# Attention 0's scores shared anew between GpSimd, VectorE and TensorE, and attention 1's output projection run by input chunk

## The chip, the cores and the metric

One Trainium2 chip, all 8 NeuronCores, each running the same program on its own 2 of 16 images. The metric is the device time of the slowest core in microseconds. A profile records one execution; the page and the traces below are of its slowest core.

## The reference, cut to what matters

Each image becomes 38 tokens of 256 numbers (36 patches, two class tokens), so a core holds T = 76 tokens. Two blocks follow. Attention 0 works over heads, not over tokens: within each token, 8 heads of queries meet 8 heads of keys, in two halves of 16 dimensions.

```python
def _sdpa_over_heads(q, k, v):
    scores = jnp.einsum('bsnd,bsmd->bsnm', q, k) / HEAD_DIM ** 0.25
    aw = jax.nn.softmax(scores, axis=-1)
    return jnp.einsum('bsnm,bsme->bsne', aw, v)
...
attn1 = _sdpa_over_heads(q1, k1, v)
attn2 = _sdpa_over_heads(q2, k2, v)
a = attn1 - lam * attn2          # then an RMS norm over each head, and @ Wo
```

Attention 1 is a causal attention over the 38 tokens with 16 heads of 16, ended by an output projection. Then comes a feed-forward with a router that picks one of 4 experts a token (argmax of the router's logits), and a last LayerNorm:

```python
h = h + _L0_attn_ref(_layernorm(h), ...)
h = h + _L0_ffn_ref(_layernorm(h), ...)
h = h + _L1_attn_ref(_layernorm(h), ...)      # ends in the output projection o_w
h = h + _L1_ffn_ref(_layernorm(h), ...)
```

## The kernel before

The program is one straight line for each engine, written out by hand, with semaphores between them: `wait(name, n)` holds an engine until event `name` has been counted n times. There are no loops over tiles of tokens: all 76 tokens of a core are one tile. `step(...)` on an engine waits for the end of the instruction just issued. On TensorE an f32 matmul is two passes of the array, and `keep_warm(n)` issues n bf16 matmuls of no use that keep the engine busy. All DMA issues stand on SP's queue, but for one small one on ScalarE's; none stands in the places of the change.

Attention 0, scores. Queries and keys of half 0 have their columns ordered dimension by dimension, those of half 1 head by head. They come out of TensorE in PSUM (`query0`, `key0`, `query1`, `key1`); ScalarE copies keys and query0 to SBUF (`qk0`, `k1`), which GpSimd needs since it reads SBUF only.

- Half 0: for each of D0 = 16 dimensions the 8 x 8 products of heads go to `prod0`. VectorE makes dimensions 10 to 15 in one instruction (L832), GpSimd 0 to 9 in two of 5 (L1075). TensorE sums the 16 dimensions into PSUM by multiplying each with the identity, 16 matmuls (L380), those of VectorE's first, then GpSimd's as they come; `sum0_done` tells of the end.
- Half 1: VectorE makes all 8 x 8 x 16 = 1024 products in `prod1` (L838) and sums them over the 16 dimensions (L840).
- Then VectorE takes the maxima (L845) and subtracts them (L846), ScalarE takes the exponential (L683), VectorE mixes the halves (L848 to L852, `amix_ready`), and VectorE and GpSimd make the products with the values (L859, L1085), which TensorE sums (L408).

GpSimd goes on from `prod0` to a sum in the feed-forward's weights `wf` (L1080, `wf_summed`), whose row means ScalarE takes (L654) after the exponential. TensorE goes on from the sum to the values' projection (L363).

Attention 1, end. The mixed values `on` are turned in two chunks of 128 columns (L530); ScalarE copies each to `aT1` (L740, `ot_copied`). The output projection has E = 256 inputs in EC = 2 chunks c and 256 outputs in 2 halves j. It goes by half: for each j both input chunks. The mean of the result is added in `bank[7]` by `add_mean` (L319), again a matmul for each chunk. VectorE adds the residual half by half (`hc3T`, L954), ScalarE squares each (L744), TensorE takes the router's logits (L541) and the variance (L545), chunk by chunk in turns, and four products of the feed-forward's first part (L553). The reciprocal root of the variance goes by VectorE (L962), GpSimd (L1043) and TensorE (L326) and is needed before the feed-forward's matmuls (L612).

Of the kernel before, what the change touches and what calls it, by code (L numbers as in the profile page):

```python
# [18 lines left out]
ALU = mybir.AluOpType  # L19
ACT = mybir.ActivationFunctionType  # L20
AX = mybir.AxisListType.X

CORES = 8
P = 128
# [6 lines left out]
T = GB * S  # L31
# [5 lines left out]
EC = E // P  # L37
H0, D0 = 8, 16
# [24 lines left out]
U_FIRST = 4  # L63
WARM = 256
NV = 5
POOL_DIMS, DIMS_A_STEP = 10, 5

CONSTS = {"ident": P, "lam": 4 * D0, "lnwb": 2, "hmask": HR, "vmask": KT * D1,
          "vones": KT, "causal": S, "rowsel": P, "blk": H0 // EC, "bo": EC, "beta": EC,
# [3 lines left out]
def tower_kernel(nc, embed, rows_sel, const, wqkv, w0, wl1, wr, b1, w1, wo2, gamma, out):  # L73
    with ExitStack() as ctx:
        def sb(name, shape, dt=F32):
            return ctx.enter_context(nc.sbuf_tensor(name, shape, dt))
# [14 lines left out]
        for name, width in CONSTS.items():  # L91
# [9 lines left out]
        wq1, wk1, wv1, wo1 = (wl1_sb[:, i] for i in range(4))  # L101
# [23 lines left out]
        nm_o1 = sb("nm_o1", [P, EC])  # L125
# [4 lines left out]
        attnT, hc1T, xn1T, hc2T, aT1 = (wide[:, i * EC:(i + 1) * EC, :] for i in range(5))  # L130
# [13 lines left out]

        qk0 = sb("qk0", [P, E])
        k1 = sb("k1", [P, P])
        prod0 = sb("prod0", [P, D0, H0, H0])
        prod1 = sb("prod1", [P, H0, H0, D0])
        mx0 = sb("mx0", [P, 2, H0])
# [84 lines left out]
            q1_done k1_done q1_copied hc2_repeated km_ready v1_done v1_copied vb0_ready vb1_ready vb_ones keysel_ready s1_done s1_sub p1_ready pt_done pt_act pt_dve  # L234
            pv_done on_ready ot_done ot_copied wo1_done hc3_ready sq3_ready var3_done var3_ready rstd3_ready
            r3b_done b1_ready logit_done oh_ready oh_rows_ready ohb_done ohb_ready unpicked_done b1_done up_b1_ready b1_tok_ready ohT_done ohT_ready xn3_ready xm_ready up_done ff_ready
            mean_done xbo_ready y_done h3b_ready h3_turned h3_rows_ready y_ready key0_done query0_done key1_done query1_done eps_set std1_ready std2_ready std4_ready mean4_ready""".split()
        ev = {n: sem(n) for n in names}


# [1 line left out]
        s0 = psum[0:T, 5:7, 0:H0 * H0]  # L242
# [5 lines left out]
        wo1_out = bank[5][:, 0:TP], bank[1][:, 0:TP]  # L248
# [39 lines left out]
        def _(pe):  # L288
            mm = nc.tensor.matmul

            def wait(name, n=1):
                pe.wait_ge(ev[name], n)

            def keep_warm(n, started=True, o=bank[7][:, WARM:2 * WARM]):

                for _ in range(n):  # L300
                    mm(o, still[:, :].to_broadcast([P, P]), still[:, :].to_broadcast([P, WARM]), start=not started, stop=not started,  # L301
                       skip_group_check=True)

            def turned_product(dst, w, x, js=range(EC), ready=None):

                for j in js:
                    for c in range(EC):
                        if ready:
                            wait(ready, c + 1)
                        last = mm(dst[j], w[:, c, j * P:(j + 1) * P], x[:, c, :], start=(c == 0), stop=(c == EC - 1))  # L310
                return last
# [1 line left out]
            def halves(bank_):  # L313
                return [bank_[:, j * TP:(j + 1) * TP] for j in range(EC)]

            def add_mean(neg_row_means, x, stop=False):

                for c in range(EC):
                    last = mm(bank[7][:, 0:TP], neg_row_means[:, c:c + 1].to_broadcast([P, P]), x(c),  # L319
                              start=False, stop=(stop and c == EC - 1))  # L320
                return last
# [15 lines left out]
            for c in range(PC):  # L337
                if c in TOK_LOADS:
                    pe.wait_ge(d_embed[TOK_LOADS.index(c)], 16)
                for j in range(EC):  # L340
                    last = mm(h0[j], patches_sb[:, c, :], tok_w_sb[:, c, j * P:(j + 1) * P], start=(c == 0), stop=(c == PC - 1))  # L341
# [29 lines left out]
            project(query1, 1, slice(0, P)).then_inc(ev["query1_done"], 1)  # L371


            dims = [*range(POOL_DIMS, D0), *range(POOL_DIMS)]
            for k, d in enumerate(dims):
                if d == POOL_DIMS:
                    wait("prod0_dve")
                elif d < POOL_DIMS and d % DIMS_A_STEP == 0:
                    wait("prod0_pool", d // DIMS_A_STEP + 1)
                last = mm(s0[:, 0], ident[0:T, 0:T], prod0[0:T, d].rearrange("p n m -> p (n m)"), start=(k == 0),  # L380
                          stop=(k == D0 - 1))
            last.then_inc(ev["sum0_done"], 1)

            pe.wait_ge(d_qkv[2], 16)
# [26 lines left out]
            n = H0 // EC  # L411
# [116 lines left out]
            for c in range(EC):  # L528
                wait("on_ready", c + 1)
                nc.tensor.transpose(mixed_turned[c], on_flat[:, c * P:(c + 1) * P], ident[:, :]).then_inc(ev["ot_done"], 1)  # L530
            keep_warm(2)
            wait("wo1_ready")
            for j in range(EC):
                turned_product(wo1_out, wo1, aT1, js=(j,), ready="ot_copied").then_inc(ev["wo1_done"], 1)
            add_mean(nm_o1, lambda c: aT1[:, c, :], stop=True).then_inc(ev["mean_done"], 1)


            pe.wait_ge(d_small, 16)
# [228 lines left out]
        def _(dve):  # L767
# [15 lines left out]
            def step(ins):  # L783

                need(mark(ins))
# [21 lines left out]
            for c in range(EC):  # L807
# [27 lines left out]
            wait("query1_done")  # L835
            q = query1.rearrange("p (n d) -> p n d", n=H0)
            k = k1[0:T, :].rearrange("p (n d) -> p n d", n=H0)
            step(tt(prod1[0:T], q.unsqueeze(2).to_broadcast([T, H0, H0, D0]),  # L838
                    k.unsqueeze(1).to_broadcast([T, H0, H0, D0]), ALU.mult))
            step(red(s0[:, 1].rearrange("p (n m) -> p n m", n=H0), prod1[0:T], AX, ALU.add))  # L840


            scores = s0.rearrange("p i (n m) -> p i n m", n=H0)
# [13 lines left out]
            for m0, m1 in ((0, 2), (2, 4), (4, NV)):  # L857
                n = m1 - m0
# [169 lines left out]
        def _(pool):  # L1028
# [3 lines left out]
            def wait(name, n=1):  # L1032
                pool.wait_ge(ev[name], n)

            def step(ins):

                count[0] += 1
                ins.then_inc(s_pool, 1)
                pool.wait_ge(s_pool, count[0])
# [36 lines left out]
                   k[:, d].unsqueeze(2).to_broadcast([T, DIMS_A_STEP, H0, H0]), ALU.mult).then_inc(ev["prod0_pool"], 1)  # L1076


            pool.wait_ge(d_w0, 16)
            tt(wf[:, :, :], wf[:, :, :], disha.unsqueeze(1).to_broadcast([P, EC, E]), ALU.add).then_inc(ev["wf_summed"], 1)  # L1080

# [113 lines left out]
```

## Time and profile before

| what | us |
|---|---|
| median of 3 runs | 62.9 (62.5 to 63.33) |
| profiled execution | 63.14 |
| its span, slowest core | 61.3 |
| spans of the 8 cores | 59.9 to 61.3 |
| TensorE busy in the span | 53.5 (87%) |
| VectorE busy | 27.3 (45%) |
| ScalarE busy | 22.7 (37%) |
| GpSimd busy | 12.7 (21%) |

The span runs from the first to the last instruction of a core; the execution's time is 1.84 us longer. Busy shares are of the whole span and say little of one stage. PE is TensorE's matmuls, PEld its weight loads, DVE VectorE, ACT ScalarE, POOL GpSimd. A row of the timeline merges neighbouring instructions of one line.

### The profile page before, as it was taken

To read this page: it belongs to the slowest core of one execution; us is meant where nothing else is said; L and a number is where in the kernel's file an instruction comes from. 1 tells how busy PE (TensorE), PEld (TensorE's weight loads), DVE (VectorE), ACT (ScalarE), POOL (GpSimd) and SP (SyncE) were. 2 spreads that over 40 slices of the span, in tenths; PEclk is the share of its full clock that TensorE was granted. 3 is DMA by queue.
4 is the path that set the end of the run, shared out by engine and by line. 5 is a ranking of instruction groups with operands and counts; after the bars stand their busy time and mean duration, and the time that the engine had idled before them with its cause. 6 is when DMAs were issued, how large, how long until landed. Compare 5 with 4: busy or idle time off the path is not lost.

```text
span 61.3 us, 1251 instructions; the slowest of 8 cores (59.9 to 61.3 us)
## 1 busy us (share of the span) xinstructions
PE 53.5 (87%) x480; PEld 47.2 (77%) x480; DVE 27.3 (45%) x97; ACT 22.7 (37%) x64; POOL 12.7 (21%) x37
## 2 busy tenths in 40 slices
PE   4999359898999799999999999999999999999400
PEld 3786339588896677879868869999999999999300
DVE  1000004949969624156979753689511511000650
ACT  2600000457479453337919233902610110132900
POOL 6920007639408960000004000300000000000000
PEclk9999999999999999999999999999999999999999
DMA  0799999998999999899951000000000000000001
GB/s 0 219 236 220 257 296 320 312 315 298 245 326 305 396 353 337 300 342 332 348 215 49 0 0 0 0 0 11 0 0 0 0 0 0 0 11 0 0 0 54
DMA packets 2550, 9.34 MB, mean 152 GB/s; under 512 B 452, under 2 KB 880, under 8 KB 1776
## 3 DMA queue, kind: packets, MB, share of 16 engines
q1 hardware_dynamic: 2480, 9.19, 48.1%
q8 instruction: 4, 0.07, 0.4%
q10 hardware_dynamic: 64, 0.06, 0.3%
q14 instruction: 2, 0.02, 0.1%
HBM read 9.17 MB, written 0.08 MB: 151 GB/s over the span
## 4 chain that ended last, share of the span: by engine, by line
PE 64%; DVE 14%; DMA 12%; ACT 2%; issue 2%; SPq 1%; DVEq 0%; ACTq 0%
PE psum L612 20%; DMA embed_sb<-in_embed 12%; PE psum L310 8%; PE psum L579 5%; PE psum L301 4%; PE psum L553 3%; PE psum L466 3%; PE psum L319 3%; PE psum L408 2%; DVE prod L838 2%; DVE psum L840 2%; PE psum L326 2%; PE psum L341 2%; PE psum L363 2%; SPq L267 1%
## 5 line engine op out<-in xcount | busy, mean ns | idle before, releaser
L612 PE MATMUL psum<-wide,w_sb 128*128 128x128 f32 (+1 forms) x112 | 14.6, 270 | 0.0
L612 PEld LDWEIGHTS psum<-wide,w_sb 128*128 128x128 f32 x112 | 14.0, 192 | 0.0
L301 PE MATMUL psum<-still 128*128 128x256 bf16 x50 | 8.2, 311 | 0.9 <-POOL still L1045 0.9
L301 PEld LDWEIGHTS psum<-still 128*128 128x128 bf16 x50 | 5.5, 115 | 2.0 <-POOL still L1045 0.9
L579 PE MATMUL psum<-wo_sb,wide 128*76 128x128 f32 x32 | 5.9, 274 | 0.0
L341 PE MATMUL psum<-embed_sb 128*76 128x128 f32 x24 | 3.2, 278 | 1.9 <-DMA embed_sb<-in_embed 1.9
L804 DVE BATCH_NORM_STATS2 stats<-psum 76x6 f32<-76x128 f32 x2 | 0.5, 295 | 8.8 <-PE psum L341 8.8
L341 PEld LDWEIGHTS psum<-embed_sb 128*76 128x76 f32 x24 | 2.6, 147 | 2.3 <-DMA embed_sb<-in_embed 2.3
L758 ACT ACTIVATE wide<-up_b 128x76 f32<-128x76 f32 x6 | 1.5, 264 | 7.0 <-DVE up_b L988 7.0
L988 DVE TENSOR_TENSOR up_b<-psum,b_tok 128x76 f32<-128x76 f32 x5 | 1.2, 238 | 6.4 <-PE psum L612 6.1
L669 ACT ACTIVATE hc0T<-psum 128x76 f32<-128x76 f32 x2 | 0.4, 233 | 9.0 <-PE psum L354 9.0
L310 PE MATMUL psum<-wide,wl_sb 128*128 128x128 f32 x24 | 3.6, 284 | 0.0
L579 PEld LDWEIGHTS psum<-wo_sb,wide 128*76 128x76 f32 x32 | 3.5, 148 | 0.0
L363 PE MATMUL psum<-wqkv_sb,hc0T 128*76 128x128 f32 (+1 forms) x20 | 3.0, 296 | 0.2 <-ACT hc0T L669 0.2
L310 PEld LDWEIGHTS psum<-wide,wl_sb 128*128 128x128 f32 x24 | 3.1, 191 | 0.1
L1012 DVE BATCH_NORM_STATS2 stats<-psum 76x6 f32<-76x128 f32 x2 | 0.5, 295 | 5.2 <-PE psum L579 5.2
L1104 POOL TENSOR_TENSOR vb<-v,const_sb 114x240 f32<-114x240 f32 x1 | 0.6, 617 | 10.2 <-ACT v L730 10.2
L310 PE MATMUL psum<-wide,w_sb 128*128 128x128 f32 x16 | 2.6, 295 | 0.0
L363 PEld LDWEIGHTS psum<-wqkv_sb,hc0T 128*76 128x76 f32 x20 | 2.2, 147 | 0.5 <-issue 0.3
L380 PEld LDWEIGHTS psum<-prod,const_sb 76*76 76x76 f32 x32 | 2.3, 148 | 0.4 <-DVE prod L832 0.4
L380 PE MATMUL psum<-prod,const_sb 76*76 76x64 f32 x32 | 2.4, 234 | 0.2 <-DVE prod L832 0.2
L1043 POOL TENSOR_TENSOR rstd<-var,expo 76x2 f32<-76x2 f32 (+1 forms) x2 | 1.3, 662 | 5.8 <-DVE var L962 5.3
(198 smaller groups left out, 101.5 us busy)
## 6 DMA issues: line engine op xcount, KB each, us to landing
w_sb<-in_w SPq DMA_DIRECT2D x4, 1024.0 KB, 18.6
wl_sb<-in_wl SPq DMA_DIRECT2D x1, 1024.0 KB, 10.6
wo_sb<-in_wo SPq DMA_DIRECT2D x1, 1024.0 KB, 14.7
embed_sb<-in_embed SPq DMA_DIRECT2D x3, 332.0 KB, 6.0
wqkv_sb<-in_wqkv SPq DMA_DIRECT2D x3, 256.0 KB, 6.1
w_sb<-in_w SPq DMA_DIRECT2D x1, 640.0 KB, 8.3
const_sb<-in_const SPq DMA_DIRECT2D x1, 217.5 KB, 5.7
out<-y SPq DMA_DIRECT2D x1, 80.0 KB, 1.7
```

Source lines behind the costliest of these rows:

```text
L301: mm(o, still[:, :].to_broadcast([P, P]), still[:, :].to_broadcast([P, WARM]), start=not started, stop=not started, skip_group_check=True)
L310: last = mm(dst[j], w[:, c, j * P:(j + 1) * P], x[:, c, :], start=(c == 0), stop=(c == EC - 1))
L319: last = mm(bank[7][:, 0:TP], neg_row_means[:, c:c + 1].to_broadcast([P, P]), x(c), start=False, stop=(stop and c == EC - 1))
L341: last = mm(h0[j], patches_sb[:, c, :], tok_w_sb[:, c, j * P:(j + 1) * P], start=(c == 0), stop=(c == PC - 1))
L363: last = mm(o, hc0T[:, c, :], wqkv_sb[:, i, c, cols], start=(c == 0), stop=(c == EC - 1))
L380: last = mm(s0[:, 0], ident[0:T, 0:T], prod0[0:T, d].rearrange("p n m -> p (n m)"), start=(k == 0), stop=(k == D0 - 1))
L466: last = mm(value_rows[b], keys, wv1[:, c, :], start=(c == 0), stop=(c == EC - 1))
L553: last = mm(unpicked[:, e, :], w1_sb[:, 0, c * NX + e, :], hc3T[:, c, :], start=(c == 0), stop=(c == EC - 1))
L579: last = mm(y_out[c], hT[:, f, 0:T], wo2_sb[:, f, c * P:(c + 1) * P], start=(f == 1), stop=(f == FC - 1), skip_group_check=True)
L612: last = mm(o[:, 0:n], w1_sb[:, f, c * NX + e, :], xm[:, e, c, 0:n], start=(k == 0), stop=(k == NX * EC - 1), skip_group_check=True)
L758: fn(hT[:, f, 0:T], x, ACT.Gelu).then_inc(ev["ff_ready"], 1)
L1043: return tt(dst, x, exponents, ALU.pow)
```

## The change

Attention 0, half 0: when its ten dimensions are there, GpSimd adds dimensions 7 and 8 onto 5 and 6 (`pairs_ready`), so that TensorE sums 14 slices instead of 16, in the order 10 to 15, 0 to 4, 9, then 5 and 6. Half 1: VectorE first copies the queries of the last two heads out of PSUM to `q1_last`; GpSimd then makes these two heads' products (`prod1_pool`), VectorE those of the other six; VectorE sums the six, waits for GpSimd, and sums the two. GpSimd's sum in `wf` comes behind all this.

Attention 1: the output projection goes by input chunk, and the mean's matmul of chunk 0 stands between the two chunks; the two warm matmuls ahead of it are gone.

```diff
+POOL_DIMS, DIMS_A_STEP, PAIRS = 10, 5, 2
+POOL_HEADS = 2
...
@@ TensorE, sum of prod0
-            dims = [*range(POOL_DIMS, D0), *range(POOL_DIMS)]
+            paired = range(DIMS_A_STEP, DIMS_A_STEP + PAIRS)
+            dims = [*range(POOL_DIMS, D0), *range(DIMS_A_STEP), *range(DIMS_A_STEP + 2 * PAIRS, POOL_DIMS), *paired]
             for k, d in enumerate(dims):
                 if d == POOL_DIMS:
                     wait("prod0_dve")
-                elif d < POOL_DIMS and d % DIMS_A_STEP == 0:
-                    wait("prod0_pool", d // DIMS_A_STEP + 1)
+                elif d == 0:
+                    wait("prod0_pool", 1)
+                elif d == DIMS_A_STEP + 2 * PAIRS:
+                    wait("prod0_pool", 2)
+                elif d == DIMS_A_STEP:
+                    wait("pairs_ready")
...
@@ TensorE, output projection of attention 1
-            keep_warm(2)
             wait("wo1_ready")
-            for j in range(EC):
-                turned_product(wo1_out, wo1, aT1, js=(j,), ready="ot_copied").then_inc(ev["wo1_done"], 1)
-            add_mean(nm_o1, lambda c: aT1[:, c, :], stop=True).then_inc(ev["mean_done"], 1)
+            for c in range(EC):
+                wait("ot_copied", c + 1)
+                for j in range(EC):
+                    last = mm(wo1_out[j], wo1[:, c, j * P:(j + 1) * P], aT1[:, c, :], start=(c == 0), stop=(c == EC - 1))
+                    if c == EC - 1:
+                        last.then_inc(ev["wo1_done"], 1)
+                if c == 0:
+                    add_mean(nm_o1, lambda c: aT1[:, c, :], chunks_=(0,))
+            add_mean(nm_o1, lambda c: aT1[:, c, :], chunks_=(1,), stop=True).then_inc(ev["mean_done"], 1)
...
@@ VectorE, second half of the scores
+            n = H0 - POOL_HEADS
+            nc.vector.tensor_copy(q1_last[0:T], q[:, n:H0]).then_inc(ev["q1_last_ready"], 1)
-            step(tt(prod1[0:T], q.unsqueeze(2).to_broadcast([T, H0, H0, D0]),
-                    k.unsqueeze(1).to_broadcast([T, H0, H0, D0]), ALU.mult))
-            step(red(s0[:, 1].rearrange("p (n m) -> p n m", n=H0), prod1[0:T], AX, ALU.add))
+            step(tt(prod1[0:T, 0:n], q[:, 0:n].unsqueeze(2).to_broadcast([T, n, H0, D0]),
+                    k.unsqueeze(1).to_broadcast([T, n, H0, D0]), ALU.mult))
+            red(s0[:, 1, 0:n * H0].rearrange("p (n m) -> p n m", n=n), prod1[0:T, 0:n], AX, ALU.add)
+            wait("prod1_pool")
+            step(red(s0[:, 1, n * H0:].rearrange("p (n m) -> p n m", n=POOL_HEADS), prod1[0:T, n:H0], AX, ALU.add))
...
@@ GpSimd, behind its two multiplies for prod0
+            a, b, c = (DIMS_A_STEP + i * PAIRS for i in range(3))
+            wait("prod0_pool", 2)
+            tt(prod0[0:T, a:b], prod0[0:T, a:b], prod0[0:T, b:c], ALU.add).then_inc(ev["pairs_ready"], 1)
+            wait("q1_last_ready")
+            wait("k1_copied")
+            n = H0 - POOL_HEADS
+            tt(prod1[0:T, n:H0], q1_last[0:T].unsqueeze(2).to_broadcast([T, POOL_HEADS, H0, D0]),
+               k1[0:T, :].rearrange("p (m d) -> p m d", m=H0).unsqueeze(1).to_broadcast([T, POOL_HEADS, H0, D0]),
+               ALU.mult).then_inc(ev["prod1_pool"], 1)
```

`add_mean` gets the argument `chunks_` (both chunks unless given).

## Rows read from the trace of the kernel before

**Rows 1.** The page: granted TensorE clock in 40 slices, in tenths.
```profile
PEclk9999999999999999999999999999999999999999
```

**Rows 2.** Chain of waits in attention 0: start us, us, engine and line.
```profile
13.91 1.23 DVE prod L838
15.17 1.22 DVE psum L840
...
16.46 0.30 DVE mx L845
```

**Rows 3.** The same chain, the feed-forward's first and last matmuls.
```profile
41.15 1.79 PE psum L612 x16
...
56.94 0.23 PE psum L579 x2
```

**Rows 4.** Timeline of attention 0's scores: start us, us, engine, line.
```profile
13.32 1.43 POOL L1075 TENSOR_TENSOR prod<-qk 76x320 f32<-76x320 f32 x2 [1.08 <-ACT qk L675]
13.96 2.40 PE L380 MATMUL psum<-prod,const_sb 76*76 76x64 f32 x32 [0.15 <-DVE prod L832]
14.71 1.27 POOL L1080 TENSOR_TENSOR w_sb<-w_sb 128x512 f32<-128x512 f32 x1
17.58 0.41 ACT L654 ACTIVATE junk<-w_sb 128x256 f32<-128x256 f32 x1
```

**Rows 5.** Groups by form, GpSimd and VectorE: xcount | busy us, mean ns | idle before.
```profile
L1085 POOL TENSOR_TENSOR prodv<-amix,v 76x256 f32<-76x256 f32 x3 | 1.8, 626 | 2.6 <-DVE amix L852 2.6
L1075 POOL TENSOR_TENSOR prod<-qk 76x320 f32<-76x320 f32 x2 | 1.4, 733 | 1.1 <-ACT qk L675 1.1
L859 DVE TENSOR_TENSOR prodv<-psum,amix 76x512 f32<-76x512 f32 x2 | 1.3, 682 | 0.0
L859 DVE TENSOR_TENSOR prodv<-psum,amix 76x256 f32<-76x256 f32 x1 | 0.4, 410 | 0.0
```

**Rows 6.** Timeline of VectorE: three products in a row (512, 512, 256), a small read of PSUM.
```profile
18.57 1.62 DVE L859 TENSOR_TENSOR prodv<-psum,amix 76x512 f32<-76x512 f32 x3
...
33.39 0.22 DVE L933 TENSOR_SCALAR vb<-psum,vscale 38x16 f32<-38x16 f32 x1
```

**Rows 7.** Timeline of attention 1's output projection, residual, squares, router.
```profile
36.03 0.23 ACT L740 ACTIVATE wide<-psum 128x76 f32<-128x76 f32 x1 [1.53 <-PE psum L530]
36.28 0.38 PE L301 MATMUL psum<-still 128*128 128x256 bf16 x2
36.48 0.23 ACT L740 ACTIVATE wide<-psum 128x76 f32<-128x76 f32 x1 [0.21 <-PE psum L530]
36.50 1.20 PE L310 MATMUL psum<-wide,wl_sb 128*128 128x128 f32 x8
37.29 0.24 DVE L954 TENSOR_TENSOR hc3T<-psum,wide 128x76 f32<-128x76 f32 x1 [1.23 <-PE psum L310]
37.54 0.61 PE L319 MATMUL psum<-wide,nm_o 128*128 128x128 f32 x4
37.56 0.27 ACT L744 ACTIVATE sq<-hc3T 128x76 f32<-128x76 f32 x1 [0.85 <-DVE hc3T L954]
37.74 0.24 DVE L954 TENSOR_TENSOR hc3T<-psum,wide 128x76 f32<-128x76 f32 x1 [0.21 <-PE psum L310]
38.01 0.27 ACT L744 ACTIVATE sq<-hc3T 128x76 f32<-128x76 f32 x1 [0.18 <-DVE hc3T L954]
38.08 0.28 PE L545 MATMUL psum<-mean_col,sq 128*76 128x1 f32 x2
```

**Rows 8.** Timeline of TensorE in two narrow windows: starts of single passes.
```profile
36.76 0.60 PE L310 MATMUL psum<-wide,wl_sb 128*128 128x128 f32 x3
36.98 0.50 PE L310 MATMUL psum<-wide,wl_sb 128*128 128x128 f32 x3
```

**Rows 9.** Timeline from the variance to the LayerNorm's factor.
```profile
38.90 0.59 POOL L1043 TENSOR_TENSOR rstd<-var,expo 76x1 f32<-76x1 f32 x1 [5.29 <-DVE var L962]
39.55 0.49 PE L326 MATMUL psum<-const_sb,rstd 76*128 76x128 f32 x2
```

More of the change, by code:

```diff
@@ L65 @@
 NV = 5
-POOL_DIMS, DIMS_A_STEP = 10, 5
+POOL_DIMS, DIMS_A_STEP, PAIRS = 10, 5, 2
+POOL_HEADS = 2
 CONSTS = {"ident": P, "lam": 4 * D0, "lnwb": 2, "hmask": HR, "vmask": KT * D1,
@@ L146, in tower_kernel @@
         k1 = sb("k1", [P, P])
+        q1_last = sb("q1_last", [P, POOL_HEADS, D0])
         prod0 = sb("prod0", [P, D0, H0, H0])
@@ L236, in tower_kernel @@
             r3b_done b1_ready logit_done oh_ready oh_rows_ready ohb_done ohb_ready unpicked_done b1_done up_b1_ready b1_tok_ready ohT_done ohT_ready xn3_ready xm_ready up_done ff_ready
-            mean_done xbo_ready y_done h3b_ready h3_turned h3_rows_ready y_ready key0_done query0_done key1_done query1_done eps_set std1_ready std2_ready std4_ready mean4_ready""".split()
+            mean_done xbo_ready y_done h3b_ready h3_turned h3_rows_ready y_ready key0_done query0_done key1_done query1_done eps_set std1_ready std2_ready std4_ready mean4_ready prod1_pool pairs_ready q1_last_ready""".split()
         ev = {n: sem(n) for n in names}
@@ L314, in halves, with add_mean @@
                 return [bank_[:, j * TP:(j + 1) * TP] for j in range(EC)]
-            def add_mean(neg_row_means, x, stop=False):
-                for c in range(EC):
+            def add_mean(neg_row_means, x, stop=False, chunks_=range(EC)):
+                for c in chunks_:
                     last = mm(bank[7][:, 0:TP], neg_row_means[:, c:c + 1].to_broadcast([P, P]), x(c),
@@ L377, in _ @@
                     wait("prod0_dve")
-                elif d < POOL_DIMS and d % DIMS_A_STEP == 0:
-                    wait("prod0_pool", d // DIMS_A_STEP + 1)
+                elif d == 0:
[4 more added lines that the diff above has]
+                    wait("pairs_ready")
                 last = mm(s0[:, 0], ident[0:T, 0:T], prod0[0:T, d].rearrange("p n m -> p (n m)"), start=(k == 0),
-                          stop=(k == D0 - 1))
+                          stop=(k == len(dims) - 1))
             last.then_inc(ev["sum0_done"], 1)
```

## Prediction

> **What bounds the kernel now.** I read the page first: on the slowest core TensorE is busy 87% of the span (the table above) and its granted clock stays at full level, 2.4 GHz, in every slice [rows 1]. That share hides two kinds of stage, so the second view is the chain of waits in order of time. In attention 0 it runs through VectorE: the product of the second score half at 13.91, its sum at 15.17, the maximum at 16.46 [rows 2]. TensorE is not late there. After attention 1 the chain runs through TensorE: output projection, means, router, variance, and from 41.15 to 57.17 the feed-forward's matmuls, with VectorE's last LayerNorm behind them [rows 3]. So a microsecond is worth its full price in two places: on VectorE between 13.91 and 16.46, and between the output projection (36.5) and the start of the feed-forward (41.15). Everything behind is pushed or pulled by what these two give. The change touches exactly these two. The third view, the timeline of each stretch, gives the working below.
>
> **Attention 0, VectorE.** Today: product of 1024 elements for 1.22 us, sum of 1024 for 1.22 us, end 16.39, next instruction 0.07 later [rows 2, 4]. Slope and fixed part of such an instruction: 512 elements take 0.682 us and 256 take 0.410 [rows 5], so 1.06 ns an element and 0.138 us fixed (1024 gives 1.226, as measured). The change makes of this:
> - a copy of 32 elements out of PSUM ahead of the product. Three instructions in a row that wait for nothing, 1280 elements together, last 1.62 us [rows 6]: 0.138 + 1280 x 1.0625 ns + 2 x 0.06, so a further one costs 0.06 beside its elements; 32 elements add 0.03. Low bound 0.09. High bound 0.22, the full time of the nearest such row (a 16-element read of PSUM) [rows 6], if nothing overlaps. I take 0.10, since the next instruction doesn't wait for the copy: product starts 14.01.
> - product of 6 heads, 768 elements: 0.138 + 768 x 1.0625 ns = 0.954, end 14.97; the sum starts 0.03 later as today: 15.00.
> - sum of 768 elements occupies the engine for 0.82 + 0.06 = 0.88 us before the next may start: 15.88. The sum of the last 256 takes 0.41.
> If GpSimd were on time, the end is 16.29 and the maximum starts at 16.36 instead of 16.46: 0.10 us earlier. The removed 256 product elements are worth 0.27; copy and split take 0.17 of it back. The saving is small because the 256 moved products are still summed by VectorE.
> By the Trainium skill, page "VectorE: DVE Perf Modes", section "Rules for kernel authors", chained operations should be judged by their count and the count kept low. If both added instructions cost their whole fixed part (0.138 from rows 5, instead of the 0.06 spacing of rows 6), the gain would shrink by 0.16 to a loss of 0.06; the row of three products speaks for the smaller price, though no row here has a sum split in two behind a wait.
>
> **Attention 0, GpSimd.** Its two prod0 multiplies end at 13.32 + 1.43 = 14.75 [rows 4]. Times of its two-input instructions: 320 elements 0.733, 256 elements 0.626 [rows 5], so about 1.67 ns an element on 0.2 fixed, and 0.41 for 128. The added pair sum (2 x 64 = 128 elements) has to wait for the multiply's own end (some 0.08 from end to start): 14.83 to 15.24. The product of two heads (256 elements) starts at about 15.22 to 15.28, its inputs being there since 14.2: end 15.85 to 15.90, seen by VectorE some 0.05 later, 15.90 to 15.95. VectorE is free at 15.88, so the two are level and VectorE waits 0 to 0.07: I take the end of its last sum at 16.35, the maximum at 16.42: **0.04 us earlier** than today. Bounds: 0.10 earlier (above) and 0.10 later (copy 0.22 instead of 0.10, or each GpSimd hand-over 0.08 instead of overlapped). Price per element on GpSimd is 1.67 against 1.06 ns.
> The Trainium skill, "GPSIMD Engine Reference", section "4.1 Engine selection", wants elementwise work on VectorE, GpSimd being about 2x slower with two inputs, and section "3.1 Elementwise — side-by-side cycle accounting" gives 2.6 cycles an element at 1.2 GHz (2.17 ns, its figure): by that the product would arrive about 0.2 us later and the end would be a loss of 0.15 rather than a gain of 0.04. The rows speak for the smaller price.
> What is queued behind: on GpSimd the sum into wf moves from 14.71 to about 15.85 and ends near 17.1; ScalarE takes it up at 17.58 [rows 4], so 0.45 of cover is left, and past that cover every 0.1 would go into the table load and the square that follow. No DMA is issued from GpSimd or VectorE in this stretch; the SP queue is not touched.
>
> **Attention 0, TensorE.** 14 instead of 16 identity matmuls: 32 passes last from 13.96 to 16.36, 0.068 apart; 28 end 0.27 earlier, at 16.09 [rows 4]. The pair sum is there at 15.3, before its passes come up (13.96 + 24 x 0.068 = 15.6). The maximum waits for this sum and for VectorE's own (16.39): today the two are level, so without the two dropped matmuls VectorE could gain only 0.03. With them TensorE is out of the way, and VectorE's 16.35 decides; the rest of the 0.27 us becomes idle time ahead of the value products.
>
> **Output projection of attention 1.** Today: ScalarE copies the two turned chunks, done at 36.26 and 36.71; two warm matmuls start at 36.28; the eight passes of the projection follow from 36.50 to 37.42 (start of the last); four passes of the mean from 37.54; router from 37.98 [rows 7]. Passes start 0.11 apart, except where one had to wait for its chunk: 36.76 to 36.98 is twice that [rows 8]. By chunk, without the warm matmuls:
> - first pass when chunk 0 is seen, 36.31; it now waits itself, so the next starts at 36.52; two more to 36.74; the mean's two 36.86 and 36.97;
> - chunk 1 has long been there: passes at 37.08, 37.19 (half 0 complete), 37.30, 37.41 (half 1 complete), mean to 37.64.
> Half 1 completes with a pass at 37.41 against 37.42 today. Half 0 completes at 37.19 against 36.98: **0.21 later**. TensorE is free for the router at 37.75 instead of 37.98, but what it needs then comes from VectorE and ScalarE: VectorE adds half 0 from 37.50 (now 37.29) to 37.74, half 1 from 37.73 (now 37.74) to 37.97; ScalarE squares half 0 from 37.78 (now 37.56) to 38.04, half 1 from 38.01 (now 38.01). The variance's first two passes now wait for the square of half 0 until 38.09, where they start today at 38.08 [rows 7], and they pay the late start of a waiting pass. The rest follows at the same spacing: the last variance pass moves by +0.01 to +0.06. The 0.22 us of warm matmuls and the mean moved into the gap are thus removed from in front of a wait, and the wait takes them. What is late next is ScalarE's square of half 0.
> From the variance on: GpSimd's power 38.90 to 39.49, TensorE at 39.55 [rows 9], in front of which it has run eight passes of the feed-forward's first part that stand behind the variance. Both lines move with the variance, so the shift reaches the end whole: **+0.05 us**, bounds -0.10 (the first pass pays no waiting penalty, and half 1 comes 0.10 earlier) and +0.10.
>
> **Sum.** -0.04 + 0.05 = +0.01 us. The profiled execution took 63.14 us with a span of 61.3 (1.84 around it), so it would be 63.15; the median of the three runs lies 0.24 below that execution: 62.9 us. Two per cent (1.26 us) is about what a measurement of this kernel tells from no change; the three runs lie 0.8 us apart.
>
> **Rivals.**
> 1. Both halves save a little. For it: if chunk 0's first pass is not slowed the projection gives 0.10, and if GpSimd is early the scores give 0.10; together 0.2, so 62.7. If in addition ScalarE's squares were hidden altogether, the full 0.22 of the warm matmuls plus 0.10 come to 0.32: 62.6. Against it: the two squares that follow each other 0.01 apart in my working. Chance 0.22.
> 2. GpSimd becomes the bound of the scores (slower). Place: VectorE's wait for the last two heads. It decides from 15.88: each 0.1 us that GpSimd's product is seen later costs 0.1. Against it: the 320-element multiplies beside VectorE's products took the same 0.733 twice [rows 5]. If GpSimd's product could not run beside VectorE's sum of SBUF data at all, it would start at 15.9 and be seen at 16.6, the maximum at 17.07: +0.6, so 63.5. With small delays 63.1 to 63.2. Chance 0.12.
> 3. The granted clock falls after the warm matmuls are gone, and the following passes run at 1.2 instead of 2.4 GHz. Against it: two short warm matmuls go, TensorE is busy on both sides of them, and the clock was at full level in every slice [rows 1]. No row here shows the lower level in that place; doubling some 2 us of passes bounds it at +2: 65. Chance 0.03.
> 4. Faster by more than 1.26 us: no wait of that size stands in either stretch; the whole VectorE stretch touched is 2.5 us. Chance 0.03 for what I don't see.
> Forecast (net within 0.15 of nothing): 0.60. Ranges: rivals 1 and 2 with their ends 62.6 and 63.5, widened at the low side by the scatter of the runs: 62.3 to 63.5. Faster by over 2% 0.04, slower by over 2% 0.04, within 0.92.
>
> **What would show it.** Right: a 32-element copy at the start of the second product, the 768-element product at 0.95 us, the sum's last part starting within 0.1 us of the end of GpSimd's product, the maximum 2.45 to 2.55 us after the start of the copy; VectorE's first hc3T addition 0.2 us later and its second unchanged in relation to ScalarE's copies, the two squares back to back, the router's passes waiting. Wrong: a wait of VectorE of over 0.1 us for GpSimd, the second addition over 0.1 us earlier, a granted clock below 1 between 36 and 42 us, or a GpSimd multiply that takes over 0.7 us.

## The result, and the profile after

| what | before | after |
|---|---|---|
| median of 6 runs each, side by side | 62.69 (62.36 to 63.33) | 64.11 (63.47 to 65.36) |
| profiled execution | 63.14 | 63.47 |
| its span, slowest core | 61.3 (core 0) | 61.7 (core 6) |
| ScalarE's copy of query0 to the core's end, undisturbed cores | 48.30 | 48.67 |
| the same, core 6 of after | | 49.86 |

The ratio of after to before is 1.0146 [1.0094, 1.0199]. All ratios here leave out executions in which four neighbouring cores, or the whole execution, fell well behind the others of the kernel, so a ratio holds only a part of what falls of TensorE's clock cost, while medians hold all of it. The kernel became slower, by less than 2% in the ratio and by 1.4 us in the medians. The forecast of 62.9, with a range up to 63.5, was wrong.

The time up to ScalarE's copy of query0 differs from core to core and from execution to execution by over 1 us, with the arrival of the inputs. So I measured from that copy on, core by core. There the cores of before agree within 0.04 us, and so do the undisturbed ones of after (within 0.1 in the kernels below). "Undisturbed" leaves out cores whose clock fell in mid-kernel, and cores on which ScalarE was held up by weights that landed late, so that the exponential of attention 0 came up to 0.9 us late; the profiles of before and after show no such hold-up, those of all twelve kernels below show it on some cores. Pieces of this segment, in us:

```
core, kernel          to max   to sqv   sqv-std1   std1-std2   std2-turned copy   to hc3T   to var   rest    sum
core 1, before         3.49     4.40      4.68        2.82            7.66         1.26     1.39   22.61   48.32
core 1, after          3.48     4.39      4.68        2.82            7.97         1.55     1.21   22.60   48.69
core 6, after          3.48     4.39      5.86        2.83            7.96         1.55     1.21   22.58   49.86
```

(sqv: ScalarE's squares behind the value products; std1, std2: the two following standard deviations; turned copy: ScalarE's first copy of L752, which was L740.) Three pieces differ, and only the last is one that I had forecast: +0.30 between std2 and the turned copy on all eight cores, +1.18 between sqv and std1 on core 6 alone, and +0.11 net in the output projection (its first addition later, the variance after it closer). The scores gave 0.01.

Lines are renumbered: what was L838 is L852, L840 is L854 and L856, L845 is L861, L1080 is L1107, L301 is L303, L310 is L312, L408 is L415, L612 is L624, L900 is L916.

The page of after (busy times, and the granted clock in 40 slices, in tenths) answers to [rows 1]:

```profile
PE 54.8 (89%) x474; PEld 47.9 (78%) x474; DVE 27.3 (44%) x99; ACT 22.7 (37%) x64; POOL 13.8 (22%) x39
...
PEclk9999999999999756999999999999999999999999
```

TensorE has six matmul instructions fewer and is busy 1.3 us longer. More busy time for less work is the sign of a lower clock, and the slices 7, 5, 6 stand where it fell. The view of the cores shows how unequal they are (span, mean granted clock):

```profile
core 1: 61.0 us, clock 1.000
...
core 6: 61.7 us, clock 0.972
```

Mean clocks of 0.985 to 0.995 cost nothing, here and in before (core 4 of after has 0.993 and a segment of 48.65): that fall comes at the end of the kernel. 0.972 is a fall in the middle.

Windows of TensorE on core 6 of after (window, its length and busy time, granted clock, DMA share, GB/s; the first two rows and the last two come from two tables), and then on core 1 of before:

```profile
17.00:19.00 2.00, 1.79 (x17) 1.00 1.02 317
19.00:21.00 2.00, 1.61 (x20) 0.92 0.89 344
...
21.00:22.00 1.00, 1.00 (x7) 0.50 1.07 369
...
24.00:25.00 1.00, 0.95 (x7) 0.96 0.95 344
```

```profile
17.00:19.00 2.00, 1.93 (x18) 1.00 1.00 315
19.00:21.00 2.00, 1.61 (x20) 1.00 0.97 369
21.00:23.00 2.00, 2.00 (x17) 1.00 1.05 352
```

0.50 is the level of 1.2 GHz. Ahead of the fall TensorE had been busy 1.79 of 2 us where before has 1.93. The mean of 0.92 from 19 to 21 us is 0.3 us at half level, so the fall came at about 20.7, in the warm matmuls behind the sums of squares, and full level was back soon after 24. TensorE's timeline shows what it did before: it idled for 0.21 us ahead of the value products and for 0.39 ahead of the sums of squares. The second pause is in before as well; the first is new. Core 6 of after, then core 1 of before (its products start some 0.07 behind the warm matmuls), then core 1 of after, which kept its clock:

```profile
18.15 1.51 PE L415 MATMUL psum<-const_sb,prodv 76*128 76x76 f32 x16 [0.21 <-DVE prodv L875]
20.05 0.43 PE L421 MATMUL psum<-const_sb,sqv 128*76 128x4 f32 x4 [0.39 <-ACT sqv L704]
...
20.48 1.29 PE L303 MATMUL psum<-still 128*128 128x256 bf16 x6
...
21.81 1.06 PE L303 MATMUL psum<-still 128*128 128x256 bf16 x4
22.67 2.55 PE L312 MATMUL psum<-wide,w_sb 128*128 128x128 f32 x12
```

```profile
17.79 0.61 PE L301 MATMUL psum<-still 128*128 128x256 bf16 x4
18.46 1.51 PE L408 MATMUL psum<-const_sb,prodv 76*128 76x76 f32 x16
```

```profile
20.93 0.83 PE L303 MATMUL psum<-still 128*128 128x256 bf16 x6
...
22.03 0.61 PE L303 MATMUL psum<-still 128*128 128x256 bf16 x4
22.54 1.95 PE L312 MATMUL psum<-wide,w_sb 128*128 128x128 f32 x12
```

Cores 6 and 1 of after run the same instructions, the three groups that both fences show: core 6 needs 0.46 + 0.45 + 0.60 us more busy time for them, of which 1.18 reaches std1. Warm matmuls of no use are the first to be stretched, and the real ones queue behind them.

The other new piece is on VectorE, core 1, after and then before (last bracket: idle time ahead and what ended it):

```profile
28.04 0.16 DVE L915 RECIPROCAL rstd<-std 102x1 f32<-102x1 f32 x1 [0.57 <-ACT std L731]
28.49 0.17 DVE L916 TENSOR_SCALAR nm_o<-nm_o 128x2 f32<-128x2 f32 x1 [0.29 <-issue]
28.70 0.61 DVE L918 TENSOR_SCALAR wl_sb<-wl_sb,nm_o 128x256 f32<-128x256 f32 x2
```

```profile
27.91 0.16 DVE L899 RECIPROCAL rstd<-std 102x1 f32<-102x1 f32 x1 [0.57 <-ACT std L719]
27.99 0.15 DVE L900 TENSOR_SCALAR nm_o<-nm_o 128x2 f32<-128x2 f32 x1
28.18 0.61 DVE L902 TENSOR_SCALAR wl_sb<-wl_sb,nm_o 128x256 f32<-128x256 f32 x2
```

The scaling of nm_o starts 0.08 behind the start of the reciprocal in before and 0.45 behind it in after: 0.37 us, put down to "issue", which means that the engine waited for nothing the profile shows. Neither instruction was touched by the change.

The scores, core 1 of after, in its timeline, which answers to [rows 2, 4] (`q_last` is the tile `q1_last`):

```profile
13.22 0.19 DVE L851 COPY q_last<-psum 76x32 f32<-76x32 f32 x1
...
13.32 0.95 DVE L852 TENSOR_TENSOR prod<-psum,k 76x768 f32<-76x768 f32 x1
...
14.13 0.45 POOL L1097 TENSOR_TENSOR prod<-prod 76x128 f32<-76x128 f32 x1
14.30 0.96 DVE L854 TENSOR_REDUCE psum<-prod 76x48 f32<-76x768 f32 x1
...
14.54 0.72 POOL L1101 TENSOR_TENSOR prod<-q_last,k 76x256 f32<-76x256 f32 x1
...
15.30 0.42 DVE L856 TENSOR_REDUCE psum<-prod 76x16 f32<-76x256 f32 x1
15.76 0.29 DVE L861 TENSOR_REDUCE mx<-psum 76x16 f32<-76x128 f32 x1
```

From the start of the copy to the maximum: 2.54 us, where before has 16.46 - 13.91 = 2.55 [rows 2]. GpSimd's product ends at 14.54 + 0.72 = 15.26 and VectorE's last sum starts 0.04 later. The sum of 768 had left room for it at about 15.17 (14.30 + 0.87; the 0.87 is from e8 below, where the last sum didn't wait: 14.07 to 14.94).

The output projection, core 1 of after, which answers to [rows 7, 9]:

```profile
35.62 0.23 ACT L752 ACTIVATE wide<-psum 128x76 f32<-128x76 f32 x1 [1.53 <-PE psum L537]
...
36.00 0.68 PE L542 MATMUL psum<-wide,wl_sb 128*128 128x128 f32 x4
36.06 0.23 ACT L752 ACTIVATE wide<-psum 128x76 f32<-128x76 f32 x1 [0.21 <-PE psum L537]
...
37.17 0.46 DVE L970 TENSOR_TENSOR hc3T<-psum,wide 128x76 f32<-128x76 f32 x2 [1.52 <-PE psum L542]
37.44 0.49 ACT L756 ACTIVATE sq<-hc3T 128x76 f32<-128x76 f32 x2 [1.14 <-DVE hc3T L970]
...
38.60 0.59 POOL L1059 TENSOR_TENSOR rstd<-var,expo 76x1 f32<-76x1 f32 x1 [5.40 <-DVE var L978]
39.25 0.49 PE L328 MATMUL psum<-const_sb,rstd 76*128 76x128 f32 x2
```

Counted from the first copy, VectorE's first addition comes at 1.55 (before 37.29 - 36.03 = 1.26), its second follows at once, the two squares lie back to back, and GpSimd's power starts at 2.98 (before 38.90 - 36.03 = 2.87).

### The profile page after: what moved, and what is told of

The parts are those of the page before. It is cut to its first block, busy times and chain, and to the rows that moved or that the text cites. A ratio compares the mean times of both kernels' runs of the same rounds, so it can differ in the third digit from the quotient of the medians.

```text
span 61.7 us, 1244 instructions; the slowest of 8 cores (60.6 to 61.7 us)
## 1 busy us (share of the span) xinstructions
PE 54.8 (89%) x474; PEld 47.9 (78%) x474; DVE 27.3 (44%) x99; ACT 22.7 (37%) x64; POOL 13.8 (22%) x39
## 4 chain that ended last, share of the span: by engine, by line
PE 63%; DVE 13%; DMA 9%; POOL 4%; issue 3%; ACT 3%; SPq 1%; DVEq 0%; ACTq 0%; POOLq 0%
PE psum L624 19%; DMA embed_sb<-in_embed 9%; PE psum L591 5%; PE psum L303 5%; PE psum L312 4%; PE psum L343 3%; PE psum L565 3%; PE psum L321 2%; PE psum L415 2%; POOL prod L1091 2%; PE psum L542 2%; PE psum L365 2%; PE psum L473 2%; PE psum L328 2%; PE psum L482 1%
## 5 line engine op out<-in xcount | busy, mean ns | idle before, releaser
L624 PE MATMUL psum<-wide,w_sb 128*128 128x128 f32 (+1 forms) x112 | 14.6, 270 | 0.0
L624 PEld LDWEIGHTS psum<-wide,w_sb 128*128 128x128 f32 x112 | 14.0, 192 | 0.0
L303 PE MATMUL psum<-still 128*128 128x256 bf16 x48 | 8.8, 338 | 0.9 <-POOL still L1061 0.9
L303 PEld LDWEIGHTS psum<-still 128*128 128x128 bf16 x48 | 5.4, 121 | 2.5 <-POOL still L1061 0.9
L312 PE MATMUL psum<-wide,w_sb 128*128 128x128 f32 x16 | 3.2, 349 | 0.1
L312 PEld LDWEIGHTS psum<-wide,w_sb 128*128 128x128 f32 x16 | 2.9, 257 | 0.3 <-DVE wide L899 0.2
L312 PE MATMUL psum<-wide,wl_sb 128*128 128x128 f32 x16 | 2.4, 283 | 0.0
```

What stands on the lines that cost most here:

```text
L624: last = mm(o[:, 0:n], w1_sb[:, f, c * NX + e, :], xm[:, e, c, 0:n], start=(k == 0), stop=(k == NX * EC - 1), skip_group_check=True)
```

## The experiments

Twelve kernels ran in three groups, each beside its own runs of before: e1 to e4 (before 62.79, 29 executions), e5 to e8 (63.45, 23), f2 to g2 (63.7, 28). "Segment" is the time from the query0 copy to the end on undisturbed cores; before has 48.30. "Fallen" counts executions in which at least one core had a mean granted clock under 0.98. After itself: 5 of 6, and 6 of 48 cores. Before: 4 of 29, 3 of 23 and 8 of 28, together 21 of 640 cores.

### Which half of the change costs

**e1_scores_only**: the change with the old output projection and its two warm matmuls. **e2_projection_only**: before with the new projection.

```diff
@@ e1, against after
+            keep_warm(2)
             wait("wo1_ready")
-            for c in range(EC):
...
+            for j in range(EC):
+                turned_product(wo1_out, wo1, aT1, js=(j,), ready="ot_copied").then_inc(ev["wo1_done"], 1)
```

> The scores' part of the change alone, the output projection as before. Theory A (two causes in the scores' part: an issue gap of VectorE ahead of the small scaling of nm_o1 behind the LayerNorm-2 reciprocal, 0.37 us, which reaches the end with 0.30; and TensorE's idle time ahead of the value products, behind which single cores fall to half clock): the gap stands on all 8 cores, from the copy of query0 to the end 48.60 us instead of 48.30, and in about half of the executions one core has a mean clock below 0.98 and a span 1.2 to 2.8 us longer; time about 63.5 to 64. Rival B (the projection is what costs): 62.7, no gap, clocks as before.

> The projection by chunk alone, scores as before. Theory A: +0.10 us (the copied chunk is waited for twice in a row, first pass 0.14 behind the copy's end and not 0.04), no issue gap on VectorE, no core below 0.98 but for the end of the kernel; ratio 1.000 to 1.004. Rival B: 63.6, as the whole change.

Measured: e1 63.87 (63.21 to 64.4, 6 runs), ratio 1.0125 [1.0041, 1.021], segment 48.52 to 48.61, fallen 4 of 6. e2 62.65 (62.58 to 63.1, 12 runs), ratio 1.0003 [0.9971, 1.0035], segment 48.40, fallen 0 of 12. The loss is that of the scores part, both the gap on VectorE and the falls. The projection costs 0.10 us in the trace and nothing that times can tell. One core of e1 had an earlier and longer fall (mean clock 0.945): its piece sqv to std1 took 6.54 instead of 4.68. The piece before it took 0.61 more, of which late weights account for 0.17 and the fall for 0.44.

### The gap on VectorE

The change gives VectorE two instructions more ahead of the gap: the copy and the second sum. The theory was that their number alone puts the gap where it hurts. So before got memsets of one column at its very head, some 8 us ahead of any real work of VectorE, which can delay nothing themselves.

```diff
@@ VectorE, ahead of its first instruction; 2 in e3, 1 in e5, 4 in e6
+            for i in range(2):
+                nc.vector.memset(pad[:, i:i + 1], 0.0)
```

> The kernel before with two more one-column memsets at the head of VectorE's program, where the engine sits idle for 8 us; nothing else. Theory A1 (the issue gap depends on how many instructions stand ahead on VectorE, as a fetch of instructions would make it): the gap of 0.3 to 0.4 us appears ahead of the scaling of nm_o1, as in the changed kernel, copy of query0 to end 48.60, ratio about 1.005, no clock falls. Rival A2 (the gap is a consequence of what the scores' part computes or when): no gap, 48.30, ratio 1.000.

> The kernel before with one more one-column memset at the head of VectorE's program. Theory A1 (the gap's place is a count of VectorE's instructions): with one instruction fewer ahead than in the two-memset kernel the gap falls on the next instruction, the first scaling of wo1; from the copy of query0 to the end between 48.30 and 48.60 us on undisturbed cores. Rival (the gap is there whenever anything is added): 48.60 with the gap at the scaling of nm_o1.

> The kernel before with four one-column memsets at the head of VectorE's program. Theory A1: the gap falls two instructions ahead of the scaling of nm_o1, on the wait and the reciprocal behind ScalarE's square root, where VectorE idles for 0.57 us anyway, and is hidden: 48.30 us from the copy of query0 to the end. Rival (more instructions, more gap): 48.60 or more.

VectorE on core 1 of e3, then e5, then e6:

```profile
27.76 0.16 DVE L902 RECIPROCAL rstd<-std 102x1 f32<-102x1 f32 x1 [0.57 <-ACT std L720]
28.20 0.17 DVE L903 TENSOR_SCALAR nm_o<-nm_o 128x2 f32<-128x2 f32 x1 [0.28 <-issue]
```

```profile
28.77 0.16 DVE L902 RECIPROCAL rstd<-std 102x1 f32<-102x1 f32 x1 [0.57 <-ACT std L720]
28.85 0.15 DVE L903 TENSOR_SCALAR nm_o<-nm_o 128x2 f32<-128x2 f32 x1
29.25 0.62 DVE L905 TENSOR_SCALAR wl_sb<-wl_sb,nm_o 128x256 f32<-128x256 f32 x2 [0.26 <-DVE nm_o L903]
```

```profile
28.38 0.16 DVE L902 RECIPROCAL rstd<-std 102x1 f32<-102x1 f32 x1 [0.56 <-ACT std L720]
28.46 0.15 DVE L903 TENSOR_SCALAR nm_o<-nm_o 128x2 f32<-128x2 f32 x1
```

Two memsets bring the gap of after: 0.44 from start to start (after 0.45), the piece from std2 to the turned copy 7.96, segment 48.59, and in time 63.25 (62.59 to 63.65), ratio 1.0061 [1.0022, 1.0101]. One memset moves the gap one instruction on (0.40 instead of 0.19 between the scaling of nm_o and the next), piece 7.80, segment 48.40. With four no gap shows: piece 7.67, segment 48.28, no loss. By the count it then falls where VectorE waits for std2 anyway, as I had expected. e5 and e6 ran once each (63.4 and 63.37, before 63.45), so what is said of them rests on their traces.

So the gap belongs to a position in VectorE's stream of instructions, about the sixtieth that the trace records, and not to the work. What happens there is not shown. A fetch of further instructions would fit. The DMA records speak against a refill by DMA at that moment: the packets that the profile's queue table calls "instruction" (four of 16 KB each on one queue) are absent from 26 to 30 us on core 1 of after, and one stands between 17.5 and 19.5. By the Trainium skill, page "Runtime: NRT & Kernel Launch", section "Instruction fetch mechanics", instructions are fetched ahead in sequence and the fetch hides behind the slower dispatch. If the gap is a fetch, it was not hidden here; this case's number for it is 0.37 us.

### TensorE's clock: which dropped passes do it

**e7_pair_sum_only**: before plus GpSimd's pair sum, 28 passes; VectorE as before. **e8_heads_only**: before plus the two heads on GpSimd, all 32 passes. **e4_changed_warm3**: the whole change, with three warm matmuls (0.3 us) ahead of the value products.

```diff
@@ e4, against after; TensorE ahead of the value products
-            keep_warm(0)
+            keep_warm(3)
```

> The kernel before with the pair sum on GpSimd and 14 identity matmuls, nothing else: VectorE's program is unchanged. Theory A (the dropped TensorE passes make the clock falls, the added VectorE instructions the gap): no gap, 48.30 us from the copy of query0 to the end, but in about half of the executions a core with a mean clock below 0.98 and a span 1.2 us or more longer: median 63 to 64. Rival (the falls come with the two heads on GpSimd or the gap): 62.7 and no such core.

> The kernel before with the two heads' product on GpSimd, 16 identity matmuls as before, old projection. Theory A: the gap is there (two more VectorE instructions), 48.60 us, no core below 0.98; VectorE's last sum starts without a wait for GpSimd (its product ends about 0.45 earlier without the pair sum), but the maximum starts only 0.03 to 0.06 earlier since TensorE's sum of 16 ends then: ratio 1.004 to 1.006. Rival: clock falls here too, 63.5 or more.

> The changed kernel with three warm matmuls between the mean of the input and the weights' row sums (0.33 us of TensorE work in place of the 0.27 us of dropped identity passes). Theory A: no core falls to half clock ahead of 24 us, the gap of VectorE stays, so 48.70 from the copy of query0 to the end and about 63.0 to 63.1 us, ratio 1.006. Rival C (the clock falls have nothing to do with the dropped passes): falls as in the changed kernel, 63.6 to 64.

| kernel | median (range), runs | ratio to before | to the maximum | segment | fallen |
|---|---|---|---|---|---|
| e7 | 64.06 (63.07 to 66.46), 12 | 1.0018 [0.9966, 1.0069] | 3.46 | 48.26 | 6 of 12 |
| e8 | 63.7 (63.05 to 64.67), 13 | 1.005 [1.0008, 1.0091] | 3.49 | 48.58 | 1 of 13 |
| e4 | 63.14 (62.94 to 66.29), 12 | 1.0055 [1.0018, 1.0091] | 3.48 | 48.68 | 0 of 12 |

e7 and e8 share the two causes out between them. The pair sum alone brings the maximum 0.03 forward and brings the falls, in 6 of 12 executions where the before beside it has 3 of 23. On core 2 of its profile the piece sqv to std1 took 5.87, and the page has the same dent as after:

```profile
PEclk9999999999999975699999999999999999999999
```

Its loss shows in the median, 0.6 above before, and not in the ratio. The heads alone bring the gap on VectorE (7.97) and no falls beyond before's. Their one fallen core is a case of its own: late weights held its exponential up by 0.90 us, TensorE idled for 0.86 at 16.5 us, and the level fell at 18.2. Such a wait is not enough by itself: a core of e4 with 0.72 and one of e7 with 0.88 of it kept their clock. The heads gain nothing at the maximum, which now waits 0.18 for TensorE's 32 passes, as I had said they would. e4 keeps the gap and loses the falls. Its 66.29 is one execution in which one core reached the query0 copy 3.6 us late, at a full clock.

### The clock again, with nothing else changed

**g1_before_two_warm_less**: before with two of its four warm matmuls between the scores and the value products removed, 0.22 us of work that nobody waits for. **g2_before_one_warm_more**: before with one more.

```diff
@@ g1, against before; TensorE ahead of the value products
-            keep_warm(1)
...
-            keep_warm(3)
+            keep_warm(2)
```

> The kernel before with two warm matmuls fewer around the weights' row sums (one ahead of the wait for the mixed weights, one behind it: 0.22 us of TensorE work that nothing uses). Theory A (TensorE's idle time ahead of the value products is enough): every instruction of use starts as before, 48.30 us on undisturbed cores, but a third to a half of the executions have a core below 0.98. Rival (falls need the pair sum): as the kernel before, about one execution in eight.

> The kernel before with one warm matmul more ahead of the weights' row sums. Theory A: 48.30 to 48.33 us from the copy of query0 to the end, and the falls that the kernel before has in about one execution in eight become rarer: none or one in twelve; ratio 1.000. Rival: as many as before.

g1: 65.34 (64.41 to 72.29, 7 runs), ratio 1.0219 [1.0134, 1.0304], fallen 7 of 7 executions and 26 of 56 cores. I had expected a third to a half of the executions. Its undisturbed cores have the segment of before, 48.30; core 1 took 49.51, core 6 50.31 (0.84 of it ahead of the exponential, behind late weights), core 3 50.69 (0.15 of it so). On these two late weights moved TensorE's idle time to an earlier place, ahead of the row sums: 0.80 us on core 6, 0.12 on core 3. Cores 1, 3 and 4 of g1 in windows; the last kept its clock:

```profile
17.00:19.00 2.00, 1.73 (x16) 1.00 0.87 285
19.00:21.00 2.00, 1.59 (x17) 1.00 1.03 340
21.00:23.00 2.00, 2.00 (x17) 0.74 0.96 332
```

```profile
17.00:19.00 2.00, 1.92 (x19) 1.00 0.87 244
19.00:21.00 2.00, 1.61 (x16) 0.67 0.99 328
21.00:23.00 2.00, 2.00 (x14) 0.50 1.01 348
```

```profile
17.00:19.00 2.00, 1.71 (x16) 1.00 0.96 292
19.00:21.00 2.00, 1.61 (x20) 1.00 0.93 299
21.00:23.00 2.00, 2.00 (x17) 1.00 0.98 356
```

Cores 1 and 4 did the same work with the same idle time ahead of the value products, 0.29 us, and one of them fell. Less work raises the chance of a fall; it does not decide the single core.

Over all kernels, the idle time of TensorE just ahead of the value products, on the undisturbed cores of each profile, goes with the share of fallen cores:

| idle ahead of the value products, us | kernels | fallen cores |
|---|---|---|
| 0 | e4, f2, f3, g2 | 4 of 384 |
| 0 to 0.07 | before, e2, e3, e8 | 22 of 936 |
| 0.21 on most cores | after, e1, e7 | 18 of 192 |
| 0.29 | g1 | 26 of 56 |

e5 and e6 (0 to 0.07) ran once each and had none.

g2: 63.65 (62.85 to 65.7, 12 runs), ratio 0.9969 [0.9922, 1.0015], fallen 1 of 12. Before had 8 of 28 in the same group, so one warm matmul more may help, but counts so small don't settle it.

### Both causes repaired

**f2_scores_repaired**: e1 with three warm matmuls ahead of the value products and two memsets at VectorE's head (four instructions more than before, as in e6). **f3_pair_sum_warm**: e7 with the three warm matmuls.

```diff
@@ f2, against e1
+            for i in range(2):
+                nc.vector.memset(pad[:, i:i + 1], 0.0)
...
-            keep_warm(0)
+            keep_warm(3)
```

> The scores' part of the change, old projection, with three warm matmuls ahead of the weights' row sums and two one-column memsets at the head of VectorE's program (four instructions more than before in all). Theory A (the two side effects are the whole loss): both repaired, so 48.29 us from the copy of query0 to the end, no core below 0.98, ratio 0.998 to 1.001: the scores' part is worth nothing. Rival (a third cost): above 1.003.

> The pair sum alone, with the three warm matmuls in place of the dropped passes. Theory A: 48.26 us from the copy of query0 to the end as in the pair sum alone, but no core below 0.98: ratio 0.999, and the median falls from 1 per cent above the kernel before to level with it. Rival (the pair sum itself brings the falls, by its power or its timing): half of the executions with such a core again.

f2: 63.45 (62.86 to 65.37, 12 runs), ratio 0.999 [0.9947, 1.0033], piece std2 to turned copy 7.67, segment 48.27, fallen 1 of 12. f3: 63.29 (63.03 to 65.7, 12 runs), ratio 0.9962 [0.9929, 0.9995], segment 48.26, fallen 2 of 12. I had expected none in either. With the whole scores part in place and both side effects mended, the 1.25% of e1 are gone. f3 lies 0.24 us under before by its ratio (0.03 to 0.45 by the interval). The trace shows 0.04 of it in the segment, 0.03 of that at the maximum; the rest is not explained. f3 needs no heads on GpSimd.

## Why the prediction was wrong, point by point

**The step that failed: "the rest of the 0.27 us becomes idle time ahead of the value products".** I priced that idle time at nothing, since nobody waits for TensorE there. It was right that nobody waits (the pause there grew from 0.07 to 0.21 us), and wrong that it is free: the granted clock fell in 5 of 6 executions. A fall cost its core 1.2 us (core 6 of after), and the longer one of e1 2.3 us, 1.86 and 0.44 of it in the two pieces named. The slowest of eight cores sets the time, so one fallen core is enough: 6 of 48 cores spoiled 5 of 6 executions. e7 (these passes gone, nothing else that costs), g1 (no part of the change, 0.22 us of warm work gone) and e4 (0.3 us put back) show it from three sides.

**The clock was my rival 3, in the wrong place.** I watched the projection's two warm matmuls, from 36 to 42 us, gave it 0.03 and bounded it at +2 us. There it did nothing: e2, 0 falls in 12. [rows 1] showed full level in every slice of one core of one execution, and I read that as safety. The view of the cores already had core 5 of before at 0.988. That one is the harmless fall at the end, but I had not asked for the distribution at all. By the Trainium skill, page "TensorE: Matmul & The Clock Gate", section "What's actually happening", the low level is the resting state and recent activity releases it, with the place of the change varying from run to run. This case agrees: core 6 stood at 0.50 from about 20.7 to 24.1 us behind less work, and seven cores with the same program kept full level.

**A cost that no step had: the gap on VectorE.** My "copy and split take 0.17" counted the added instructions where they stand. They also shift everything behind them in the engine's stream, and +0.30 us came out 13 us later, on all eight cores. No row of before shows the gap. By the count of e3 and e5 it would fall on the second scaling of wl_sb or just behind it, where the starts are 0.27 us apart as in e6; how it stays hidden there is not shown. e3 brings it back without the change, in e6 it is gone again.

**Attention 0, VectorE: right.** Copy 0.10 until the product (taken 0.10), product 0.946 (0.954), product to sum 0.98 (0.99), sum of 768 to where the next can start 0.87 in e8 (0.88).

**Attention 0, GpSimd: mis-sized.** The product of 256 took 0.722, not the 0.626 of [rows 5], and the pair sum 0.450, not 0.41. VectorE so waited 0.13 instead of 0 to 0.07 (a wait of over 0.1 was one of my wrong signs), and of 0.04 us gain 0.01 was left. GpSimd's 256-element products for the values still take 0.626 in after, so it looks like the form of the operands, though no run changed that alone, and the 320-element row with two repeated inputs (0.733) was no better guide. I had named over 0.7 as a wrong sign, and it came too. Pair sum and product together took 1.17 us, where my rows gave 1.04. The other price that I weighed, 2.17 ns an element by the page "GPSIMD Engine Reference" of the Trainium skill, section "3.1 Elementwise — side-by-side cycle accounting", gives 1.23 by my estimate, with the fixed part of 0.2 from the rows. The measured time lies nearer to that than to my rows, which I had said "speak for the smaller price". Rival 2 therefore had its mechanism and its point of decision, but it ate only the gain.

**TensorE is out of the way: right, and of little use.** e8 waits 0.18 for the 32 passes, e7 gains its 0.03 ("VectorE could gain only 0.03" counted the other way round), f2 with both gains 0.01. The moved heads are worth nothing: with them the maximum is at 3.48, without them at 3.46.

**Output projection: direction and mechanism right, size +0.11 instead of +0.05.** Half 0 was forecast 0.21 later and came 0.29 later; half 1 was forecast unchanged and came 0.06 later (37.39 - 35.62 = 1.77 against 37.74 - 36.03 = 1.71). The squares follow each other as forecast. The mis-sized term is the first pass of chunk 0, taken at 0.05 behind the end of the copy. It starts 0.15 behind it (35.62 + 0.23 = 35.85 to 36.00). The new code has a wait of its own ahead of a matmul, which may be the reason; that was not tried apart. The bound of +0.10 was just reached.

**The sum.** Scores -0.01, projection +0.10, gap +0.30 give +0.37 to +0.39, as the segment has it (48.67 against 48.30). e4, with gap and projection but without falls, lies 0.35 above its before. The medians lie 1.42 apart; the 1.05 that are left fit a fall of 1.2 us or more in 5 of 6 executions. They are not all clock, though: the one execution of after without a fallen core took 63.57, and six executions can't part the falls from the scatter of the inputs' arrival. The range of 62.3 to 63.5 allowed for the known terms and the scatter, and for nothing that a removed piece of idle work or an added instruction does elsewhere.

## What to carry to other kernels

Price the passes that a change takes from TensorE twice: by who waits for them, and by what the engine's activity becomes in that stretch. Where a kernel carries warm matmuls, give back as much work as you drop, and count fallen cores over many executions, because one profile of one core shows little. When an engine gets one or two instructions more, compare the idle times put down to "issue" all the way to its end, since a stall may have moved onto the critical path far behind the edit. Two or four tiny instructions at its head tell whether it is position or work.

## What the runs showed of the hardware that I had not expected

- Removing 0.22 us of work from a stretch in which TensorE was busy 1.93 of 2 us brought the 1.2 GHz level in mid-kernel on 26 of 56 cores (g1). Removing 0.27 us did so on 6 of 48 (after) and 7 of 96 (e7). Both leave their idle time ahead of the value products, 0.29 us in g1 and 0.21 in the others, so the share of falls goes with the size of that pause rather than with the amount of work removed. Why so small a step makes so much is open.
- A fall in mid-kernel cost its core 1.2 to 1.3 us, or 2.2 to 2.3 in the two longer ones that a profile caught (e1, g1). Deeper ones (mean clock 0.85 to 0.87, 68 to 72 us) came in single executions of before as well as in g1 and are not explained here. In the profiles no core at 0.984 or above lost anything by it.
- VectorE stalled for 0.37 us at a fixed place in its instruction stream, on all eight cores of after and e3; in before and e6, with two instructions fewer or more, nothing of it shows.
- GpSimd's time for 256 elements was 0.626 in one form of operands and 0.722 in another, with 0.450 for 128 and 0.732 for 320.
- A VectorE copy of 32 elements, shown as 0.19 us, delayed the next instruction's start by only 0.10.
